# Moving six DMA transposes ahead of two weight loads in a vision-transformer block, with every engine's program put in a new order

## The chip, the core and the metric

The kernel runs on one core of one Trainium2 chip. The metric is the device time of one execution in microseconds (us). The engines are named as in the profile: PE is TensorE (PEld its weight loads), DVE is VectorE, ACT is ScalarE, POOL is GpSimd, and SP is SyncE, which here issues nearly all DMAs.

## The reference, cut to what matters

```python
h = patches(x) @ tok_W.T + b                 # 32 images, 3 channels, 112x112 pixels, 49 patches of 16x16, 256 features
a = layernorm(h)
pos_ret = (cos*cumsum(cos*(a@Wpv+bpv)) + sin*cumsum(sin*(a@Wpv+bpv))) / 16      # cos, sin of pos_phases
key     = pi * tanh(a@Wk+bk)
gate    = sigmoid(gelu([a, shift(a)]@Wg1+bg1) @ Wg2 + bg2)
kv_mem  = cumsum(cos/sin(shift(key)) * (a@Wkv+bkv) * gate)
kv_ret  = (cos(key)*kv_mem_cos + sin(key)*kv_mem_sin) / (sqrt(max(cumsum(gate),1)) * 16)
bw      = softmax(gelu(a@Wb1+bb1) @ Wb2 + bb2)
h  = h + a + (layernorm(bw0*pos_ret + bw1*kv_ret)*ln_g+ln_b) @ Wo + bo
t  = sign(w) * (abs(w) > 0.5*mean(abs(w)))   # ternary weights, for w_up [1024,256] and w_down [256,1024]
h  = h + rms(gelu(rms(layernorm(h)) @ t_up.T)) @ t_down.T
```

## The kernel before, in words

The 32 images are two halves of 16. Each half gives two groups of 8 images (392 tokens), so the groups 0 and 1 come from the first half and 2 and 3 from the second. `embed(g, j)` multiplies one sixth of the pixels (j = 0 to 5, two per colour channel) of group g with the patch weights: 6 matmuls on 392 columns. For the first half PE itself transposes the pixels (`x_transposes`). For the second half the transposition is done by DMA: ACT splits off the f16 heads of the pixels (`pixel_heads(c)`), DVE the f16 rests (`pixel_rests(c)`), and SP then issues for each channel c one DMA transpose of the heads into `x_h` and one of the rests into `x_l`. These overwrite the first half's pixels, so the heads' transpose also waits until `embed(0, j)` and `embed(1, j)` of this channel are done (semaphores `embedded[0]`, `embedded[1]`). `embed(2, j)` and `embed(3, j)` wait for both transposes of their channel (`x_flipped[c]`).

The two feed-forward weights `up_f` and `dn_f` (1 MB each) become ternary: ACT sums their magnitudes (`weight_sums(0)`, `weight_sums(1)`, L692), PE adds these over the partitions (`weight_means(n)`, L1558), DVE makes the thresholds (`thresholds(n)`, L1099 to L1101) and then `ternary_below(n)` (L1109) and `ternary(n)` (L1114), PE transposes (`ternary_to_F`, L1634) and ACT copies. The f32 parts of DVE's temporary `below` lie in `tokw_f`.

Per group there follow: `h_bias` (L658 on ACT, L1036 on DVE), `h_to_T` (L1507, transposes), `stats_h`, the power -0.5 on POOL (`pow_rstd`, L513), `h_offsets`, `normalise_h` (ACT, L668), `residual` and `biased_h` (DVE), `x1_to_F` (L1513), the projections (L1567), position terms and their prefix sums (`pos_terms` L1126, `scan_pos` L1175), keys, values and gates (`shifted_key_terms` L1165, `scan_kv` L1175), products on POOL (L526, L538), `pos_to_T`, `kv_to_T` (L1520), `blend`, `z_to_F` (L1526), `attention_out` (L1658), `second_residual`, `stats_h2`, `x2_to_F`, and the feed-forward part in four quarters q: `ffn_up(g, q)` (L1674), `ffn_gelus` and `hidden_heads` on ACT, `hidden_rests(g, q)` on DVE (L1250), `gram(g)` (L1687, the square sums of the hidden values) and `ffn_down(g, q)` (L1697). POOL's `weight_rests(b)` (L494) makes the low halves of the attention weights. `output_bias` (L1550 to L1553 on PE, L1090 and L1092 on DVE) folds ln_g, ln_b and Wo.

The order of the work is written out by hand: each engine's program is a list of calls, executed in that order, and semaphores hold an engine until its operands are there. Tables such as `UP_AT` say which of the four pairs of PSUM banks a result uses. PE's list has extra waits, which stand for PSUM banks that must be free. `keep_warm` and `fill_gap(at, n)` (L1453, L1458) are matmuls whose results nobody reads, n of them at a time. The part of SP's list around the change:

```python
for w, s, k, b in ((Wg1, ...), (Wpv, ...), (Wk, ...), (Wkv, ...), (Wb1, ...), (Wo, ...)):
    sp.dma_start(aw_f[...], ...)             # L417, six attention weights
sp.dma_start(up_f[...], w_up...)             # L419
sp.dma_start(dn_f[...], w_down...)           # L421
for c in range(C):                           # L429: heads, then rests, of each channel
    ...
```

Of the kernel before, what the change touches and what calls it, by code (L numbers as in the profile page):

```python
# [30 lines left out]
def vit_block_program(nc, x, tok_W, tok_b, phases, Wpv, bpv, Wk, bk, Wkv, bkv, Wg1, bg1, Wg2, bg2,  # L31
# [35 lines left out]
    with ExitStack() as ctx:  # L67
# [302 lines left out]
        TOKW_AT = (P23[:, 0, :], P67[:, 0, :], P45[:, 1, :])  # L370
        VEC_AT = P23[:, 0, :]
        TABLE_AT = P45[:, 1, :]
        BIAS_AT = P01
        THR_AT = (P67[:, 1, :], P01[:, 0, :])
        TERN_AT = (P23[:, 0, :], P23[:, 1, :], P23[:, 0, :], P23[:, 1, :])
        X_AT = (P01, P23, P45, P67, P23, P45)
        EMBED_AT = (P67, P01, P01, P67)
        HT_AT = (P23, P45, P45, P01)
        X1_AT = (P23, P45, P67, P23)
        G1_AT = (P23, P67, P23, P45)  # L380
        KEY_AT = (P67, P45, P01, P45)
        PV_AT = (P45, P01, P45, P67)
        KV_AT = (P23, P01, P01, P23)
        POS_AT = (P67, P67, P01, P45)
        KVT_AT = (P23, P67, P67, P01)
        Z_AT = (P45, P67, P67, P01)
        WO_AT = (P23, P01, P23, P01)
        X2_AT = (P45, P67, P23, P01)
        GRAM_AT = (P45, P45, P23, P01)
        DOWN_AT = (P01, P67, P45, P23)  # L390
        BH_AT = (P23[:, 0, :], P45[:, 0, :], P23[:, 0, :], P23[:, 0, :])
        GATE_AT = (P23[:, 0, :], P45[:, 1, :], P45[:, 0, :], P67[:, 1, :])
        LOGIT_AT = (P67[:, 1, :], P23[:, 0, :], P67[:, 0, :], P67[:, 0, :])
        UP_AT = ((P45, P01, P67, P23), (P45, P67, P23, P45), (P23, P45, P01, P23), (P01, P23, P67, P45))
# [6 lines left out]
        def _(sp):  # L401
# [12 lines left out]
            for w, s, k, b in ((Wg1, G1, 4, 0), (Wpv, PV, 2, 1), (Wk, KEY, 2, 1), (Wkv, KV, 2, 2), (Wb1, BH, 2, 2),  # L414
# [4 lines left out]
            sp.dma_start(up_f[:, :].rearrange("p (f d) -> p f d", f=FC),  # L419
                         w_up.rearrange("(f p) d -> p f d", p=128)).then_inc(up_loaded, 16)  # L420
            sp.dma_start(dn_f[:, :].rearrange("p (h f) -> p h f", h=DH),  # L421
                         w_down.rearrange("(h p) f -> p h f", p=128)).then_inc(dn_loaded, 16)
            for c in range(C):
                for piece, ready, count, dst in ((0, x_sorted[c], 2, x_h), (1, x_split[c], 1, x_l)):
                    sp.wait_ge(ready, count)
                    if piece == 0:
# [3 lines left out]
                                           pixel_pieces(c, piece)).then_inc(x_flipped[c], 16)  # L430
            out_v = out.rearrange("i l d -> (i l) d")
# [44 lines left out]
        def _(pool):  # L476
# [90 lines left out]
            weight_rests(0)  # L567
            pow_rstd(0)
            pow_rstd(1)
            bias_res(0)  # L570
            weight_rests(1)
            weight_rests(2)
            pos_products(0, 0)
            pos_products(0, 1)
            pos_sum(0)
            pow_rstd(2)
            pos_products(1, 0)
            pow_rstd(3)
            pos_products(1, 1)
            pow_gc(0)  # L580
# [3 lines left out]
            weight_rests(3)  # L584
            pos_sum(1)
            pow_gc(1)
            kv_products(1, 0)
            kv_products(1, 1)
            pos_products(2, 0)
            pos_products(2, 1)  # L590
            kv_sum(1)
            pow_z(0)
            pos_sum(2)
            pow_gc(2)
            kv_products(2, 0)
            pow_h2(0)
            pos_products(3, 0)
            pow_z(1)
            kv_products(2, 1)
            pos_products(3, 1)  # L600
            pos_sum(3)
            pow_h2(1)
            kv_sum(2)
            pow_gc(3)
            pow_z(2)
# [3 lines left out]
            kv_sum(3)  # L609
            pow_h2(2)  # L610
# [8 lines left out]
        def _(act):  # L619
# [212 lines left out]
            tokw_heads(2)  # L832
            x_heads(0, 0)
            sort_pixels(0, 1)
# [6 lines left out]
            pixel_heads(1)  # L841
            pixel_heads(2)
            phase_sines()
            h_bias(0)
            scale_weights(0)
            h_bias(1)
            weight_heads(0)
            weight_sums(0)
            weight_sums(1)
            normalise_h(0)  # L850
            normalise_h(1)
            scale_weights(1)
# [1089 lines left out]
```

## Time and profile before

| | us |
|---|---|
| median of 3 runs (lowest, highest) | 200.01 (199.88, 201.25) |
| the profiled execution | 199.59 |
| its span, first to last instruction | 197.8 |
| PE busy in the span | 187.6 (95%) |
| DVE busy | 165.3 (84%) |
| ACT busy | 126.7 (64%) |
| POOL busy | 95.0 (48%) |

The profiled execution takes 1.8 us more than its span, and is 0.4 us below the median. The busy shares are averages over stages with different limits. PE's busy time counts the matmuls whose results nobody reads. The granted TensorE clock is 1.00 of full speed (2.4 GHz) up to the last few microseconds.

### The profile page before, as it was taken

The numbers are of one execution on the slowest core, as the hardware profiler recorded it, in microseconds if no ns is written. First come the engines' busy times: TensorE is split into PE (matmuls) and PEld (weight loads), VectorE is DVE, ScalarE is ACT, GpSimd is POOL, SyncE is SP. The second block draws the span as 40 slices with busy tenths as digits, with TensorE's granted clock in tenths as the row PEclk, the third lists the DMA queues.
The fourth block names the chain that finished last, engine by engine and source line by source line (L and its number), as shares of the span: only waits on it lengthen the run. The fifth ranks groups of instructions, "written<-read, shape, count | busy, mean of one in ns | idle before, by whom it ended". The sixth has DMA issues, their size and how long they took to land.

```text
span 197.8 us, 3654 instructions
## 1 busy us (share of the span) xinstructions
PE 187.6 (95%) x1318; PEld 130.3 (66%) x1318; DVE 165.3 (84%) x385; ACT 126.7 (64%) x206; POOL 95.0 (48%) x67
## 2 busy tenths in 40 slices
PE   7799999899998999999999999899999999999991
PEld 2466567566665666665668767579859867875660
DVE  4277989799989999999999999999998879357333
ACT  0585799975486898966889494695177328637200
POOL 4012078174564873995798875990590033010020
PEclk9999999999999999999999999999999999999997
DMA  6999999990000000012221000000002000103002
GB/s 213 293 287 279 283 388 285 219 161 4 3 0 0 0 3 0 0 54 64 81 71 60 3 2 0 0 5 2 0 3 80 0 3 0 53 0 109 0 3 88
DMA packets 17710, 15.33 MB, mean 77 GB/s; under 512 B 10440, under 2 KB 16508, under 8 KB 17692
## 3 DMA queue, kind: packets, MB, share of 16 engines
q1 hardware_dynamic: 17396, 15.03, 28.2%
q8 instruction: 11, 0.18, 0.4%
q10 hardware_dynamic: 296, 0.06, 0.2%
q14 instruction: 7, 0.06, 0.1%
HBM read 9.47 MB, written 1.61 MB: 56 GB/s over the span
## 4 chain that ended last, share of the span: by engine, by line
PE 58%; DVE 18%; DMA 12%; issue 3%; SPq 3%; ACT 2%; POOL 1%; DVEq 0%
PE pair L1567 14%; PE pair L1697 11%; PE pair L1674 7%; DMA dn_f<-in_L_ffn_w_down_dram 6%; PE pair L1496 6%; PE pair L1687 6%; DMA arena<-in_x_dram 6%; DVE arena L1175 4%; DVE st L1050 3%; PE pair L1658 2%; PE pair L1520 2%; PE pair L1526 2%; DVE arena L1126 2%; SPq L417 2%; PE pair L1609 1%
## 5 line engine op out<-in xcount | busy, mean ns | idle before, releaser
L1567 PE MATMUL pair<-x_h,aw_h 128*128 128x392 f16 x88 | 29.3, 333 | 0.1
L1567 PE MATMUL pair<-x_h,aw_l 128*128 128x392 f16 x88 | 29.3, 332 | 0.0
L1567 PE MATMUL pair<-x_l,aw_h 128*128 128x392 f16 x88 | 29.2, 332 | 0.0
L1175 DVE TENSOR_TENSOR_SCAN arena<-inside,arena 128x784 f32<-128x784 f32 x16 | 28.8, 1813 | 0.0
L1496 PE MATMUL pair<-x_h,tokw_hl 128*128 128x392 f16 x96 | 25.2, 329 | 0.0
L1697 PE MATMUL pair<-dnT,arena 128*128 128x256 f16 (+1 forms) x208 | 24.9, 273 | 0.0
L801 ACT ACTIVATE pair<-pair 128x768 f32<-128x768 f32 (+1 forms) x16 | 13.0, 814 | 17.1 <-PE pair L1674 17.1
L1697 PEld LDWEIGHTS pair<-dnT,arena 128*128 128x128 f16 (+1 forms) x208 | 19.7, 98 | 4.0 <-issue 1.5
L1674 PE MATMUL pair<-x_h,upT 128*128 128x384 f16 (+1 forms) x64 | 21.1, 330 | 1.0 <-DVE arena L1165 0.9
L1674 PE MATMUL pair<-x_l,upT 128*128 128x384 f16 (+1 forms) x64 | 21.0, 329 | 0.0
L1250 DVE TENSOR_TENSOR arena<-pair,arena 128x768 f16<-128x768 f32 (+1 forms) x16 | 15.3, 968 | 4.5 <-ACT arena L808 4.4
L526 POOL TENSOR_TENSOR arena<-arena,table 128x784 f32<-128x784 f32 x8 | 14.9, 1864 | 6.9 <-DVE arena L1175 6.9
L1496 PE MATMUL pair<-x_l,tokw_hl 128*128 128x392 f16 x48 | 15.8, 329 | 0.0
L563 POOL TENSOR_TENSOR sr<-ss,p_half 128x3 f32<-128x3 f32 (+1 forms) x4 | 3.6, 890 | 22.6 <-DVE ss L1261 22.6
L555 POOL TENSOR_TENSOR zrs<-zve,p_minus_half 128x3 f32<-128x3 f32 (+1 forms) x4 | 4.2, 1043 | 20.4 <-DVE zve L1213 20.4
L1496 PEld LDWEIGHTS pair<-x_h,tokw_hl 128*128 128x128 f16 x96 | 9.5, 98 | 6.0
L808 ACT ACTIVATE arena<-pair 128x768 f16<-128x768 f32 (+1 forms) x16 | 13.0, 822 | 0.4
L1567 PEld LDWEIGHTS pair<-x_h,aw_l 128*128 128x128 f16 x88 | 8.6, 98 | 6.3
L1567 PEld LDWEIGHTS pair<-x_h,aw_h 128*128 128x128 f16 x88 | 8.6, 98 | 5.7 <-DVE x_h L1217 0.2
L1687 PE MATMUL pair<-arena 128*128 128x256 f16 (+1 forms) x104 | 12.3, 267 | 0.0
L1567 PEld LDWEIGHTS pair<-x_l,aw_h 128*128 128x128 f16 x88 | 8.6, 98 | 5.6 <-issue 0.2
L1687 PEld LDWEIGHTS pair<-arena 128*128 128x128 f16 (+1 forms) x104 | 9.3, 98 | 2.4 <-issue 1.1
(209 smaller groups left out, 463.9 us busy)
## 6 DMA issues: line engine op xcount, KB each, us to landing
arena<-in_x_dram SPq DMA_DIRECT2D x6, 784.0 KB, 7.7
up_f<-in_L_ffn_w_up_dram SPq DMA_DIRECT2D x1, 1024.0 KB, 10.3
dn_f<-in_L_ffn_w_down_dram SPq DMA_DIRECT2D x1, 1024.0 KB, 12.5
out_dram<-aw_f SPq DMA_DIRECT2D x4, 256.0 KB, 2.1
tokw_f<-in_L_tok_W_dram SPq DMA_DIRECT2D x1, 768.0 KB, 4.5
aw_f<-in_L_attn_Wg_dram SPq DMA_DIRECT2D x1, 512.0 KB, 8.0
out_dram<-aw_f SPq DMA_DIRECT2D x4, 128.0 KB, 2.7
aw_f<-in_L_attn_Wpv_dram SPq DMA_DIRECT2D x1, 256.0 KB, 7.6
```

The source lines that it names most:

```text
L526: nc.gpsimd.tensor_tensor(halves(m), halves(m), tab, ALU.mult).then_inc(pos_multiplied, 1)
L555: nc.gpsimd.tensor_tensor(zrs[:, g, 0:NTW[g]], zve[:, g, 0:NTW[g]], p_minus_half[:, 0:NTW[g]], ALU.pow).then_inc(zrs_done, 1)
L801: nc.scalar.activation(u, u, ACT.Gelu).then_inc(gelu_done, 1)
L808: nc.scalar.activation(ghl[:, 2 * q:2 * q + 2, 0, 0:TW[g]], UP_AT[g][q][:, :, 0:TW[g]], ACT.Copy).then_inc(g_head, 1)
L1050: ins = nc.vector.bn_stats(st[0:rows(t), t, :], src[0:rows(t), t * D:(t + 1) * D])
L1175: nc.vector.tensor_tensor_scan(m, inside[:, :], u, 0.0, ALU.mult, ALU.add).then_inc(done, 1)
L1250: nc.vector.tensor_tensor(ghl[:, 2 * q:2 * q + 2, 1, 0:TW[g]], UP_AT[g][q][:, :, 0:TW[g]], ghl[:, 2 * q:2 * q + 2, 0, 0:TW[g]], ALU.subtra ...
L1496: ins = mm(EMBED_AT[g][:, m, 0:TG].rearrange("p (w r) -> p w r", w=SIDE), w[:, j * D + m * 128:j * D + (m + 1) * 128], v[:, j, :].rearrang ...
L1567: ins = mm(images(o), w[:, at:at + 128], v, start=(n == 0), stop=(n == total - 1))
L1674: ins = mm(UP_AT[g][q][:, f % 2, 0:TW[g]], upT[:, k, f * 128:(f + 1) * 128], v[:, k, :], start=(i == 0), stop=(i == 2 * DH - 1))
L1687: ins = mm(o, v[:, 0, :], v, start=(f == 0 and t % 2 == 0), stop=(f == FC - 1 and t in (1, 2)))
L1697: ins = mm(wide(DOWN_AT[g])[0:n, t, :], ghl[:, f, a, t * 128:t * 128 + n], dnT[:, f, :], start=(f == 0 and a == 0 and t % 2 == 0), stop=(f ...
```

## The change

The loads of `up_f` and `dn_f` stand behind the six DMA transposes in SP's list, and no longer ahead of them. Since the ternary weights then come later, the lists of PE, DVE, ACT and POOL are in another order from start to end, with other PSUM banks and other waits for them. The operations themselves are the same, except for the matmuls that nobody reads: `keep_warm` issues 25 and no longer 26, `fill_gap` 6 and no longer 19.

```diff
-            sp.dma_start(up_f[:, :].rearrange("p (f d) -> p f d", f=FC),
-                         w_up.rearrange("(f p) d -> p f d", p=128)).then_inc(up_loaded, 16)
-            sp.dma_start(dn_f[:, :].rearrange("p (h f) -> p h f", h=DH),
-                         w_down.rearrange("(h p) f -> p h f", p=128)).then_inc(dn_loaded, 16)
             for c in range(C):
...
                     sp.dma_start_transpose(dst[:, PH * c:PH * (c + 1), :].rearrange("p k (w r) -> p (k w) r", w=SIDE),
                                            pixel_pieces(c, piece)).then_inc(x_flipped[c], 16)
+            sp.dma_start(up_f[:, :].rearrange("p (f d) -> p f d", f=FC),
+                         w_up.rearrange("(f p) d -> p f d", p=128)).then_inc(up_loaded, 16)
+            sp.dma_start(dn_f[:, :].rearrange("p (h f) -> p h f", h=DH),
+                         w_down.rearrange("(h p) f -> p h f", p=128)).then_inc(dn_loaded, 16)
...
-        UP_AT = ((P45, P01, P67, P23), (P45, P67, P23, P45), (P23, P45, P01, P23), (P01, P23, P67, P45))
+        UP_AT = ((P01, P23, P45, P01), (P45, P67, P45, P23), (P23, P01, P45, P67), (P01, P45, P67, P23))
```

On ACT `weight_sums(0)` moves behind `x1_heads(0)`, and `weight_sums(1)` behind `h_bias(2)`. On POOL `weight_rests(1)` and `weight_rests(2)` move ahead of `pow_rstd(0)`. On PE `output_bias` moves ahead of `h_to_T(0)`, and the second half's twelve `embed` calls, with `x1_to_F(0)` among them, follow directly on `h_to_T(1)`; `weight_means` and `ternary_to_F` come after them.

SP's list before, from the last attention weight on:

```order
11 L417 DMA aw_f<-in_L_attn_Wo_dram 128x2x256
12 L419 DMA up_f<-in_L_ffn_w_up_dram 128x8x256
13 L421 DMA dn_f<-in_L_ffn_w_down_dram 128x2x1024
14 L429 DMA_TRANSPOSE x_h<-arena 128x14x112 [waits embedded1,embedded0,x_sorted0]
15 L429 DMA_TRANSPOSE x_l<-arena 128x14x112 [waits x_split0]
```

and now:

```order
11 L417 DMA aw_f<-in_L_attn_Wo_dram 128x2x256
12 L425 DMA_TRANSPOSE x_h<-arena 128x14x112 [waits embedded1,embedded0,x_sorted0]
13 L425 DMA_TRANSPOSE x_l<-arena 128x14x112 [waits x_split0]
14 L425 DMA_TRANSPOSE x_h<-arena 128x14x112 [waits embedded1,embedded0,x_sorted1]
15 L425 DMA_TRANSPOSE x_l<-arena 128x14x112 [waits x_split1]
16 L425 DMA_TRANSPOSE x_h<-arena 128x14x112 [waits embedded1,embedded0,x_sorted2]
17 L425 DMA_TRANSPOSE x_l<-arena 128x14x112 [waits x_split2]
18 L427 DMA up_f<-in_L_ffn_w_up_dram 128x8x256
19 L429 DMA dn_f<-in_L_ffn_w_down_dram 128x2x1024
```

Each weight load now stands behind all waits of the transposes.

DVE's list before, from the offsets of group 0 to the first prefix sum (`scan_pos(0, 0)`, the last row; L1036 is `h_bias`, L1075 and L1070 the residuals, L1079 `x1_rests`):

```order
61 L1065 TENSOR_REDUCE nmr<-nr 98x4
62 L1099 TENSOR_REDUCE thr_sum<-pair 128x1
...
69 L1109 TENSOR_SCALAR tokw_f<-up_f,thr 128x2048
70 L1075 TENSOR_TENSOR res<-pair,ring_T 98x1024
71 L1070 TENSOR_TENSOR pair<-pair,bias_T 98x1024
72 L1114 SCALAR_TENSOR_TENSOR up_t<-up_f,thr,tokw_f 128x2048
73 L1079 TENSOR_TENSOR x_l<-pair,x_h 128x16x49
74 L1075 TENSOR_TENSOR res<-pair,ring_T 98x1024
75 L1109 TENSOR_SCALAR tokw_f<-dn_f,thr 128x2048
76 L1114 SCALAR_TENSOR_TENSOR dn_t<-dn_f,thr,tokw_f 128x2048
77 L1126 SCALAR_TENSOR_TENSOR arena<-pair,vec_s,table 128x392 x4
78 L1175 SCALAR_TENSOR_TENSOR arena<-inside,arena 128x784
```

and now:

```order
62 L1075 TENSOR_TENSOR res<-pair,ring_T 98x1024
63 L1079 TENSOR_TENSOR x_l<-pair,x_h 128x16x49
64 L1036 TENSOR_SCALAR hF<-pair,vec 128x7x56 x2
65 L1099 TENSOR_REDUCE thr_sum<-pair 128x1
...
69 L1109 TENSOR_SCALAR tokw_f<-up_f,thr 128x2048
70 L1114 SCALAR_TENSOR_TENSOR up_t<-up_f,thr,tokw_f 128x2048
...
74 L1109 TENSOR_SCALAR tokw_f<-dn_f,thr 128x2048
75 L1114 SCALAR_TENSOR_TENSOR dn_t<-dn_f,thr,tokw_f 128x2048
76 L1126 SCALAR_TENSOR_TENSOR arena<-pair,vec_s,table 128x392 x4
```

The thresholds of both weights stand behind the residuals and behind `h_bias(2)` and `h_bias(3)` (row 64), which before came after the first prefix sum.

DVE's list before, from `x2_rests(0)` (L1246) to the first three `hidden_rests` (L1250), with some rows left out:

```order
158 L1246 TENSOR_TENSOR x_l<-pair,x_h 128x768
159 L1225 SCALAR_TENSOR_TENSOR dn_f<-pair,zrs,dn_f 128x256 x3
160 L1165 TENSOR_TENSOR arena<-pair,key_c 128x784
...
168 L1165 TENSOR_TENSOR arena<-pair,key_s 128x784
169 L1250 TENSOR_TENSOR arena<-pair,arena 128x2x384
170 L1191 TENSOR_REDUCE kvw<-expo 128x3
171 L1250 TENSOR_TENSOR arena<-pair,arena 128x2x384 x2
```

and now:

```order
163 L1250 TENSOR_TENSOR arena<-pair,arena 128x2x384
164 L1165 TENSOR_TENSOR arena<-pair,key_c 128x784
165 L1250 TENSOR_TENSOR arena<-pair,arena 128x2x384
166 L1191 TENSOR_REDUCE kvw<-expo 128x4
167 L1144 TENSOR_REDUCE denom<-expo 128x4
168 L1175 SCALAR_TENSOR_TENSOR arena<-inside,arena 128x784
169 L1250 TENSOR_TENSOR arena<-pair,arena 128x2x384 x2
...
174 L1165 TENSOR_TENSOR arena<-pair,key_s 128x784
```

Two key products and one prefix sum (`scan_pos(3, 1)`) stand behind the first `hidden_rests` now, and before ahead of it.

## Rows read from the trace of the kernel before

**Rows 1.** Stretches: length, busy PE PEld DVE ACT POOL (instructions), clock, DMA share, GB/s.

```profile
28.90:36.40 7.50, 6.57 (x46) 5.22 (x44) 6.54 (x30) 7.35 (x20) 5.88 (x7) 1.00 1.18 293
...
45.90:128.80 82.90, 81.04 (x537) 53.98 (x534) 81.11 (x152) 61.78 (x99) 59.08 (x32) 1.00 0.07 20
128.80:193.60 64.80, 64.53 (x514) 49.16 (x514) 47.40 (x129) 32.51 (x49) 18.15 (x14) 1.00 0.06 20
```

**Rows 2.** The chain that ended last: start, duration, engine and line.

```profile
21.03 12.46 DMA dn_f<-in_L_ffn_w_down_dram
...
36.57 4.00 PE pair L1496 x24
...
136.50 2.62 PE pair L1687 x24
...
187.69 5.88 PE pair L1697 x48
```

**Rows 3.** PE in order of time, between the two halves' embeddings.

```profile
28.92 0.33 PE L1543 MATMUL pair<-ident,th_abs 98*128 98x98 f32 x2
...
31.22 1.03 PE L1550 MATMUL pair<-aw_f,lnbb 128*98 128x256 f32 x4
...
33.89 1.58 PE L1458 MATMUL pair<-ones 128*128 128x128 f32 x12
36.22 0.35 PE L1558 MATMUL pair<-abs_sum,ones 128*128 128x4 f32 x2 [0.75 <-ACT dn_t L692]
```

**Rows 4.** SP in order of time: its first and its last transpose.

```profile
25.68 4.77 SPq L429 DMA_TRANSPOSE x_h<-arena  x1
...
39.80 2.00 SPq L429 DMA_TRANSPOSE x_l<-arena  x1
```

**Rows 5.** Line L429: issue to landing of its six transposes.

```profile
DMA to landing us min/median/max: 3.9/5.5/9.2
```

**Rows 6.** DMA issues: KB each, median us to landing.

```profile
up_f<-in_L_ffn_w_up_dram SPq DMA_DIRECT2D x1, 1024.0 KB, 10.3
dn_f<-in_L_ffn_w_down_dram SPq DMA_DIRECT2D x1, 1024.0 KB, 12.5
...
aw_f<-in_L_attn_Wo_dram SPq DMA_DIRECT2D x1, 256.0 KB, 8.3
```

**Rows 7.** DVE in order of time, the instructions that change places.

```profile
36.61 0.16 DVE L1099 TENSOR_REDUCE thr_sum<-pair 128x1 f32<-128x4 f32 x1 [0.78 <-PE pair L1558]
...
36.94 1.28 DVE L1109 TENSOR_SCALAR tokw_f<-up_f,thr 128x2048 f16<-128x2048 f32 x1
...
41.01 2.93 DVE L1114 SCALAR_TENSOR_TENSOR up_t<-up_f,thr,tokw_f 128x2048 f16<-128x2048 f32 x1
...
53.29 0.91 DVE L1036 TENSOR_SCALAR hF<-pair,vec 128x392 f32<-128x392 f32 x1
...
55.04 1.78 DVE L1175 TENSOR_TENSOR_SCAN arena<-inside,arena 128x784 f32<-128x784 f32 x1
...
127.89 0.96 DVE L1165 TENSOR_TENSOR arena<-pair,key_s 128x784 f32<-128x784 f32 x1
128.77 0.95 DVE L1250 TENSOR_TENSOR arena<-pair,arena 128x768 f16<-128x768 f32 x1
```

**Rows 8.** POOL in order of time, two forms at two durations each.

```profile
31.01 2.13 POOL L494 TENSOR_TENSOR aw_l<-aw_f,aw_h 128x1024 f16<-128x1024 f32 x1 [0.38 <-ACT aw_h L705]
33.10 1.04 POOL L513 TENSOR_TENSOR nr<-ve,p_minus_half 98x4 f32<-98x4 f32 x1
...
43.13 2.80 POOL L494 TENSOR_TENSOR aw_l<-aw_f,aw_h 128x1024 f16<-128x1024 f32 x1 [1.34 <-ACT aw_h L705]
...
67.18 2.42 POOL L513 TENSOR_TENSOR nr<-ve,p_minus_half 98x4 f32<-98x4 f32 x1 [0.57 <-DVE nr L1060]
```

**Rows 9.** ACT in order of time, the two normalisations.

```profile
35.98 3.73 ACT L668 ACTIVATE ring_T<-pair,nmr,nr 98x256 f32<-98x256 f32 x8
```

**Rows 10.** The unread matmuls of L1458 after 60 us.

```profile
L1458 PE MATMUL pair<-ones x26: 272/275/377, 69.5 to 123.9; 128*128 128x128 f32 x26
```

More of the change, by code:

```diff
@@ L1302, in _ @@
             h_bias(1)
-            table_copy()
+            output_bias()
             stats_h(0)
             stats_h(1)
-            output_bias()
             h_offsets(0)
-            thresholds(0)
             h_offsets(1)
-            thresholds(1)
-            ternary_below(0)
             residual(0)
             biased_h(1)
+            residual(1)
+            x1_rests(0)
+            h_bias(2)
+            h_bias(3)
+            thresholds(0)
+            table_copy()
+            ternary_below(0)
             ternary(0)
-            x1_rests(0)
-            residual(1)
+            thresholds(1)
             ternary_below(1)
@@ L1752, in _ @@
-            embed(3, 3)
-            embed(2, 3)
+            embed(2, 4)
+            embed(3, 4)
+            embed(2, 5)
+            embed(3, 5)
             pe.wait_ge(x1_rest, 1)
+            weight_means(0)
+            phase_tables()
+            gate_hidden(0, 0)
+            pe.wait_ge(thr_done, 1)
+            blend_hidden(0)
+            pe.wait_ge(table_done, 1)
+            weight_means(1)
+            gate_hidden(0, 1)
+            pe.wait_ge(thr_done, 2)
             ternary_to_F(0, 0)
+            pe.wait_ge(bh_done, 1)
@@ new lines, in _ @@
+            pos_values(1)
+            pe.wait_ge(gh_done, 4)
+            key_phases(1)
+            pe.wait_ge(th_done, 2)
+            blend_hidden(1)
+            pe.wait_ge(u_pos_done, 4)
+            x1_to_F(2)
+            gate_logits(1)
+            pe.wait_ge(res_done, 3)
+            kv_values(1)
+            pe.wait_ge(res_done, 4)
+            pos_to_T(0)
+            pe.wait_ge(gate_done, 2)
+            kv_to_T(0)
+            key_phases(2)
+            pe.wait_ge(pos_scaled, 1)
+            pos_values(2)
@@ L1849, in _ @@
             ffn_up(0, 2)
-            pe.wait_ge(u_kv_done, 8)
+            pe.wait_ge(g_rest, 1)
             ffn_up(0, 3)
-            pe.wait_ge(g_rest, 1)
-            pos_to_T(3)
             pe.wait_ge(g_rest, 2)
             ffn_down(0, 0)
+            ffn_down(0, 1)
             pe.wait_ge(g_rest, 3)
             kv_to_T(2)
-            ffn_down(0, 1)
             ffn_down(0, 2)
+            gram(0, range(NQ))
+            pe.wait_ge(blend_done, 3)
+            x2_to_F(1)
+            pe.wait_ge(u_kv_done, 8)
```

520 lines of the change are left out of this document (240 added, 280 removed).

## The prediction

> **What bounds the kernel now.** I read the busy times by stretch first, then the chain of waits, then the engines in order of time wherever the chain changed engines. The stretches [rows 1] show three regimes. From 28.9 to 36.4 the DMA engines are full (share 1.18). From 45.9 to 128.8 PE and DVE are both full: DVE is busy 81.1 of 82.9 us, PE 81.0. But PE's figure holds unread matmuls: 26 records of L1458 after 60 us [rows 10], two per call, so 13 calls at some 0.26 us, 3.4 us. PE therefore does 77.6 us of useful work here and DVE 81.1, and DVE is the one that sets the pace. From 128.8 to 193.6 PE is busy 64.5 of 64.8 us while DVE has 17 us of air: PE is the bound, and what counts is only how much work PE still has when it gets there, and when. The end of the chain is that stretch [rows 2], and then a short tail.
>
> Before 46 us there is one hole. The second half's first `embed` starts at 36.4, right after `weight_means(1)`. That waited 0.75 us for ACT's sums of the second weight, behind 1.58 us of unread matmuls [rows 3], because the weight landed only after 12.46 us [rows 2]. The transposed pixels were no better: the first transpose is issued at 25.68 and, as the slowest of six, lands 9.2 us later, at 34.9 [rows 4, 5].
>
> **The front: what the change gives.** In the new lists PE goes from the first half's embeddings, done by 28.9, to `output_bias` and two `h_to_T`. From [rows 3], the tables and both `h_to_T` took 31.22 - 28.92 = 2.3 us with a short wait, of which 2.0 are the transposes, and `output_bias` 33.75 - 31.22 = 2.5. So the second half's embeddings can start at 28.9 + 2.5 + 2.0 = 33.4; the new order at the very start puts `sort_pixels` and `vector_columns` elsewhere and may give up to 0.6 us, I take 33.0. That is 3.4 us earlier than 36.4. Twenty-four matmuls take 4.00 us [rows 2], so an `embed` of six takes 1.0. Twelve of them and `x1_to_F(0)` (0.7) end at 33.0 + 12.0 + 0.7 = 45.7.
>
> Will the pixels be there? The heads' transpose of channel 0 has to wait for `embed(0, 1)`, which in the new list ends near 22.5, and then queues behind the attention weights. The last of these is issued just ahead of the first feed-forward load, which landed at 30.5 after 10.3 us and so was issued at 20.2; with 8.3 us [rows 6] it is in by about 28. The six took 11.6 us of full DMA engines before: from 33.5, when the second weight was in (21.03 + 12.46 [rows 2]), to some 45.1 (39.80 + 5.5 [rows 4, 5], less a little). That is 1.9 us each, so channel 0 is in by 28 + 3.9 = 31.9, channel 1 by 35.7, channel 2 by 39.6; they are needed at 33.0, 37.0 and 41.7. No wait, with about 1 us to spare each time.
>
> **The front: what it costs.** The weights are now last. SP issues the last transpose no sooner than six times 2.0 us after 22.5, plus what the full queue adds (the first took 4.77 to issue [rows 4]): 34.5 to 38.5. The weights then need the DMA time they had: 30.5 to 33.5 is 3.0 us for one. They land near 42.6 to 44.5 and 45.6 to 47.5, not at 30.5 and 33.5 [rows 6]. ACT's sums (2.5 us) of the first weight are done near 45.2 to 47.0, where PE wants them at 45.7. The thresholds are the more important thing: on DVE they stand behind `h_bias(3)`, which needs the last `embed` (45.7) and 0.91 us [rows 7], so DVE begins `thresholds(0)` at 46.6. At about this time before (45.9) DVE had already done `ternary_below(0)` and `ternary(0)` (1.28 and 2.93 us [rows 7]). What was cover for DVE, the wait for the pixels, is now idle: it has little to do between its statistics (done near 36) and 46.6 but the residuals.
>
> The normalisation of group 0 lies in that gap. POOL's `weight_rests(1)` and `(2)` now stand ahead of `pow_rstd(0)`: with 2.13 us for 1024 columns [rows 8] from 29.1 on, POOL reaches it at about 36, and it takes 1.04. Then 4 of the 8 normalisations (3.73 us for 8 [rows 9]), a wait for the second power, and 1.1 for the residual give `res_done` at 40.6. PE wants it at 41.0. Just covered.
>
> **DVE from there to the first hidden rests.** DVE paces this stretch, so I count its work in instructions. From `thresholds(0)` to the first `hidden_rests` the new list holds the same instructions as the old one from 45.9 to 128.77, with these differences. Added: `ternary_below(0)` 1.28, `ternary(0)` 2.93, two thresholds at 36.94 - 36.61 = 0.33 each, the table copy 0.36, a small one: 5.3. Gone from it: two `h_bias` 1.8, two key products at 0.96, one prefix sum 1.78 [rows 7]: 5.5. So 81.1 + 5.3 - 5.5 = 80.9 us of work. With no idle time the first `hidden_rests` starts at 46.6 + 80.9 = 127.5. With the 1.8 us of idle time that DVE had before [rows 1] it is 129.3. I take the middle, 128.4, against 128.77 before: 0.4 us early. So the late weights cost DVE nothing net, because 3.7 us of work has been pushed behind this point.
>
> **PE from there to the end.** The pushed work comes back between the quarters. Before, four `hidden_rests` were done 4.3 us after the first began. Now a key product (0.9) and a prefix sum (1.7) stand between them, one group of small factors less. With 0.9 for each rest: the second is done at 128.4 + 0.9 + 0.9 + 0.9 = 131.1, the third at 131.1 + 1.8 + 0.9 = 133.8. PE then goes: `ffn_down(0, 0)` and `(0, 1)` at 1.3 each to 133.7, `kv_to_T(2)` 0.7 to 134.5, `ffn_down(0, 2)` to 135.8, `gram(0)` 2.7 to 138.5. Before, `gram(0)` ended at 136.50 + 2.62 = 139.1 [rows 2], but with `pos_to_T(3)` (0.87) and `z_to_F(2)` (0.66) done as well, which are still to come now. Like for like it is 138.5 against 137.6: 0.9 us late. From there PE had 0.3 us of idle time in 64.8 before [rows 1], so the new order can only match it: I find no new wait above half a microsecond, since the rests of each quarter come one `ffn_up` ahead of PE, as before. The last `gram` ends one `ffn_down` later (1.96 of the 5.88 us that covered the factors before [rows 2]), which leaves 3.9 us for some 3 us of factors; no cost.
>
> The sum: +0.9 us, rounded to 1.0 with what the new bank waits may cost. Of the 3.4 us that PE gains at the front nothing is left, since DVE's pace eats it: PE has its new idle time as waits between 50 and 125 in place of 7 unread calls. On the profiled execution 199.59 + 1.0 = 200.6; on the median 200.01 + 1.0 = **201.0 us**.
>
> The bounds: DVE without idle time gives 0.9 less, with twice it 0.9 more, so 200.1 to 201.9 by this term alone.
>
> **The rivals.** First, a faster one: PE's lead holds. The forecast lets DVE's pace take all 3.4 us of it. If DVE has no idle time (0.9), the front is another 0.6 earlier, and the unread matmuls that are gone from this stretch (13 calls out, 6 in, so 1.8 us) were no waits for DVE but held PE up, the sum is 1.0 - 3.3 = -2.3: 197.7. For it speaks that PE has 3.4 us in hand at 46 us; against it that DVE is full for 81 of 83 us. Chance 0.20.
>
> Second, slower: the power on POOL is late. POOL takes 1.04 us for it at 33.10 but 2.42 at 67.18, and 2.80 in place of 2.13 for 1024 columns at 43.13 [rows 8]. If it draws the long values in its new place (0.7 for each of two rests and 1.4 for each of two powers, up to 3.5 us, less the 0.4 of cover), `x1_to_F(0)` holds PE with eight embeddings done and four to come. Everything behind, `h_bias(3)`, the thresholds, the 80.9 us, moves with it. It costs nothing up to 0.4 us of lateness and then 1:1: +1.0 + 2.5 = 203.5. Against it: DVE mostly reads PSUM there or idles. The Trainium skill ("SBUF — State Buffer", section "SBUF: two separate sides") has GpSimd and VectorE take an exclusive lock on a shared port pair for a whole instruction; by it the long rows are waits for DVE, and a DVE that idles in this gap would give the short ones. Chance 0.17.
>
> Third, slower: the weights land too late. If the transposes are issued at the pace of the first two before (4.77 and 3.58 us) rather than at 2.0, the first weight lands past 46, the sums end past 48.5, and DVE, which has nothing else it may do ahead of `thresholds(0)`, waits 2 us: 203.0. It decides from a landing at 44.0 on. The Trainium skill ("DMA: Bandwidth & Descriptors", section "Latency and other measured facts") gives 261 GB/s for a strided DMA transpose, which for 2.4 MB (six of 128 x 14 x 112 x 2 bytes) is an estimated 9.2 us and would bring the weights in 2.4 us sooner; the 11.6 us of this trace go ahead of it. Chance 0.10.
>
> Fourth, the change does not do what it says: the wait for `embed(0, j)` keeps the transposes so late that the second half starts at 36.4 anyway. Then all the cost and no gain: +3.4 on the above, 204.4. Chance 0.05, since the first half's last `embed` ends at 28.9.
>
> **How the numbers follow.** My forecast gets 0.48. A measurement of this kernel can tell about 1%, 2.0 us, from no change. Faster by more than that is the first rival, 0.20. The second to fourth are slower by more: 0.32. Within 1% is the forecast, 0.48. The range cuts half of the first rival and the last: 197.9 to 203.8.
>
> **What would show it.** In the profile after: the second half's first `embed` near 33.0 (a start at 36 is the fourth rival); `x1_to_F(0)` without a wait (a wait of over 1 us: second); `up_f` landed by 44.5 and the first L1099 at 46.6 (at 48.5: third); the first L1250 at 127.5 to 129.3; no idle time of PE above 0.5 us past 140. I am wrong if L1250 starts at the forecast time and the end still differs by over 1 us, or if DVE's busy time from its first threshold to its first L1250 is not 80.9 us within 1.

## The result, and the profile after

The changed kernel takes 201.17 us (median of 15 runs, 200.17 to 201.88) against 199.79 us for the kernel before in the same job (15 runs, 198.83 to 201.25). The ratio is 1.0079, with a 95% interval of 1.0058 to 1.0101: 1.4 us more (the difference of the medians), within the 1% that was called "no change". Executions over 1.5% above the fastest of their kernel are left out of the ratios. The profiled execution of the changed kernel took 200.89 us, with a span of 199.1; that of before took 199.59, with a span of 197.8.

The stretches, from the end of the first half's embeddings to the first threshold, from there to the first `hidden_rests`, and from there on (before, the middle stretch began at 45.9 us, which is not the first threshold but a place behind the first ternary weight; columns: length, busy PE, PEld, DVE, ACT, POOL, clock, DMA share, GB/s):

```profile
28.60:46.84 18.24, 17.50 (x110) 11.43 (x111) 13.32 (x34) 12.49 (x25) 11.33 (x7) 1.00 0.95 236
46.84:128.50 81.66, 76.27 (x512) 50.38 (x511) 79.38 (x156) 61.80 (x103) 52.85 (x28) 1.00 0.07 21
128.50:194.90 66.40, 65.62 (x519) 49.21 (x516) 50.70 (x131) 33.74 (x51) 20.08 (x15) 1.00 0.06 19
```

Before, DVE had 1.8 us of air in the long middle stretch [rows 1]; now it has 2.28, though its work there is less. PE has 5.39 us of air there and 1.5 us of unread calls, where it had 1.86 and 3.4. The third stretch is 1.6 us longer than its counterpart, and PE fills it all but for 0.78 us.

SP issues the transposes first, and the loads at the end:

```profile
22.62 4.88 SPq L425 DMA_TRANSPOSE x_h<-arena  x1
...
35.69 1.98 SPq L425 DMA_TRANSPOSE x_l<-arena  x1
37.72 1.05 SPq L427 DMA_DIRECT2D up_f<-in_L_ffn_w_up_dram  x1
38.82 0.64 SPq L429 DMA_DIRECT2D dn_f<-in_L_ffn_w_down_dram  x1
```

The first transpose is out 3.1 us sooner than before [rows 4], and the loads, with 6.0 and 8.7 us to landing, arrive last. PE in order of time, where the second half's pixels and then the weights are wanted:

```profile
31.19 1.91 PE L1507 MATMUL pair<-ident,hF 128*98 128x128 f32 x16
...
40.90 0.84 PE L1513 MATMUL pair<-ident,ring_T 98*128 98x98 f32 x8
...
46.45 0.36 PE L1558 MATMUL pair<-abs_sum,ones 128*128 128x4 f32 x2 [0.73 <-ACT up_t L692]
```

`h_to_T` ends at 33.1, and the embeddings follow with no wait, nor does `x1_to_F(0)` have one: the 3.3 us at the front are really won. `weight_means(0)` then waits 0.73 us for ACT's sums of the first weight. ACT shows why: it sat idle until that weight landed, and again for the second.

```profile
43.74 0.63 ACT L692 ACTIVATE up_t<-up_f 128x512 f16<-128x512 f32 x1 [1.15 <-DMA up_f<-in_L_ffn_w_up_dram]
...
47.53 0.63 ACT L692 ACTIVATE dn_t<-dn_f 128x512 f16<-128x512 f32 x1 [0.39 <-DMA dn_f<-in_L_ffn_w_down_dram]
```

DVE in order of time, from the first threshold to the quarter in which PE takes over:

```profile
46.84 0.16 DVE L1099 TENSOR_REDUCE thr_sum<-pair 128x1 f32<-128x4 f32 x1 [0.17 <-PE pair L1558]
...
48.75 2.35 DVE L1114 SCALAR_TENSOR_TENSOR up_t<-up_f,thr,tokw_f 128x2048 f16<-128x2048 f32 x1
...
56.11 2.23 DVE L1126 SCALAR_TENSOR_TENSOR arena<-pair,vec_s,table 128x392 f32<-128x392 f32 x4 [0.98 <-PE pair L1567]
58.70 0.97 DVE L1172 TENSOR_TENSOR_SCAN x_l<-inside,x_l 128x392 f32<-128x392 f32 x1 [0.36 <-ACT x_l L758]
59.59 3.45 DVE L1175 TENSOR_TENSOR_SCAN arena<-inside,arena 128x784 f32<-128x784 f32 x2
62.95 0.96 DVE L1079 TENSOR_TENSOR x_l<-pair,x_h 128x784 f16<-128x784 f32 x1
...
128.50 0.95 DVE L1250 TENSOR_TENSOR arena<-pair,arena 128x768 f16<-128x768 f32 x1
130.24 0.95 DVE L1250 TENSOR_TENSOR arena<-pair,arena 128x768 f16<-128x768 f32 x1
132.94 1.79 DVE L1250 TENSOR_TENSOR arena<-pair,arena 128x768 f16<-128x768 f32 x2
```

Two of DVE's waits stand right behind the ternaries: 0.98 us for `pos_values(0)` and 0.36 us for the gates. The second weight has a share in the first of them. ACT's wait of 0.39 us for it makes what ACT does next late, and PE, ahead of `pos_values(0)`, waits 0.17 us for the second sums and 0.30 us for ACT's `gelu_bh(0)` (L721):

```profile
50.24 0.36 PE L1558 MATMUL pair<-abs_sum,ones 128*128 128x4 f32 x2 [0.17 <-ACT dn_t L692]
...
53.39 0.62 PE L1634 MATMUL pair<-ident,up_t 128*128 128x128 f16 x8 [0.30 <-ACT x_l L721]
```

The first `hidden_rests` starts at 128.50, hardly sooner than before [rows 7], and the second, third and fourth are spread by a key product and a prefix sum, as the new list has it. The chain that ended last passes through `gram(0)` and PE's last calls:

```profile
136.11 2.62 PE pair L1687 x24
138.73 1.31 PE pair L1526 x12
...
190.96 3.93 PE pair L1697 x32
```

`gram(0)` ends at 138.73, 0.4 us sooner than before [rows 2], but with 1.5 us of PE's work still to come that was done by then before.

### The profile page after: what moved, and what is told of

Read it like the earlier page. It is cut to its first block, busy times and chain, and to the rows that moved or that the text cites. A ratio compares the mean times of both kernels' runs of the same rounds, so it can differ in the third digit from the quotient of the medians.

```text
span 199.1 us, 3606 instructions
## 1 busy us (share of the span) xinstructions
PE 185.4 (93%) x1291; PEld 126.9 (64%) x1291; DVE 164.0 (82%) x385; ACT 127.1 (64%) x206; POOL 94.5 (47%) x67
## 4 chain that ended last, share of the span: by engine, by line
PE 39%; DVE 28%; ACT 8%; SPq 8%; issue 8%; DMA 4%; ACTq 2%; DVEq 0%
PE pair L1697 10%; SPq L425 7%; DVE arena L1175 7%; PE pair L1674 6%; PE pair L1687 6%; DMA dn_f<-in_L_ffn_w_down_dram 4%; PE pair L1567 3%; PE pair L1496 3%; DVE arena L1126 3%; PE pair L1658 2%; PE pair L1526 2%; PE pair L1481 2%; DVE arena L1165 2%; DVE pair L1151 2%; DVE st L1050 2%
## 5 line engine op out<-in xcount | busy, mean ns | idle before, releaser
L526 POOL TENSOR_TENSOR arena<-arena,table 128x784 f32<-128x784 f32 x8 | 17.0, 2131 | 28.1 <-DVE arena L1175 28.1
L1175 DVE TENSOR_TENSOR_SCAN arena<-inside,arena 128x784 f32<-128x784 f32 x16 | 28.2, 1785 | 0.0
L1496 PE MATMUL pair<-x_h,tokw_hl 128*128 128x392 f16 x96 | 24.4, 329 | 0.0
L1250 DVE TENSOR_TENSOR arena<-pair,arena 128x768 f16<-128x768 f32 (+1 forms) x16 | 15.1, 968 | 2.6 <-ACT arena L808 2.5
L538 POOL TENSOR_TENSOR arena<-arena,key_c 128x784 f32<-128x784 f32 x4 | 9.7, 2425 | 6.7 <-DVE arena L1175 6.7
```

Source lines behind the costliest of these rows:

```text
L526: nc.gpsimd.tensor_tensor(halves(m), halves(m), tab, ALU.mult).then_inc(pos_multiplied, 1)
L538: nc.gpsimd.tensor_tensor(halves(m), halves(m), key[g % 2][:, :, :, 1:PADL], ALU.mult).then_inc(kv_multiplied, 1)
L1175: nc.vector.tensor_tensor_scan(m, inside[:, :], u, 0.0, ALU.mult, ALU.add).then_inc(done, 1)
L1250: nc.vector.tensor_tensor(ghl[:, 2 * q:2 * q + 2, 1, 0:TW[g]], UP_AT[g][q][:, :, 0:TW[g]], ghl[:, 2 * q:2 * q + 2, 0, 0:TW[g]], ALU.subtra ...
L1496: ins = mm(EMBED_AT[g][:, m, 0:TG].rearrange("p (w r) -> p w r", w=SIDE), w[:, j * D + m * 128:j * D + (m + 1) * 128], v[:, j, :].rearrang ...
```

## The experiments

All ran beside the kernel before; ratios are to it, with 95% intervals. The changed kernel itself is 1.0079; where a run is set against it in microseconds, that is the difference of the two ratios times 199.8 us, and it carries both intervals, of which that of the changed kernel alone is 0.4 us to either side.

**e1: the old issue order in the new lists.**

```diff
-            (six transposes) ; up load ; dn load
+            up load ; dn load ; (six transposes)
```

> The changed kernel's lists on all engines, but SP issues the two weight loads ahead of the transposes, as before: only the DMA part of the change is undone. If what matters is when DVE gets to its first threshold (46.84 in the changed kernel), the second half's embeddings start at 36.4 and not at 33.1, h_bias(3) and the thresholds move with them, 3.2 us, and the time is 201.2 + 3.2 = 204.4 us. If the new order of the lists alone explains the changed kernel's time, and the transposes' place does nothing, it is 201.2.

Measured: 204.77 us, ratio 1.0260 (1.0225 to 1.0295). PE's largest wait between 28 and 50 us:

```profile
PE pair L1496 <- DMA x_l<-arena: 3.8, 1, 3.8
```

In the new lists the second half needs its pixels early; without the move it waits 3.8 us for them. While PE waits, its clock falls to near its lower level (1.2 of 2.4 GHz), here in the window from 35 to 40 us, clock 0.52:

```profile
35.00:40.00 5.00, 3.22 (x10) 1.49 (x11) 2.85 (x12) 3.10 (x7) 3.60 (x4) 0.52 1.14 226
```

So the move of the transposes is worth 3.6 us within these lists, what the clock costs included, and the fourth rival (it does nothing for them) is out.

**e2: the move in the old lists.** The kernel before, with the two loads behind the transposes and nothing else.

> The kernel before with only SP's list changed: the loads behind the transposes, every other list as before. There weight_means(1) stands ahead of the second half's first embed on PE. In the changed kernel the second weight's sums ended at 50.1; with them embed starts at 50.4 in place of 36.4, and the DVE-paced theory gives 199.8 + 14 = 213.8 us (a little less if the idle time absorbs some, not under 210). If the late weights were hidden by other work, it stays under 203.

Measured in one execution: 213.22 us, 13.7 more. DVE stands still at the two thresholds, which its old list has ahead of everything from the second half's pixels, 13.75 us in all:

```profile
46.56 0.16 DVE L1099 TENSOR_REDUCE thr_sum<-pair 128x1 f32<-128x4 f32 x1 [11.24 <-PE pair L1558]
49.55 0.16 DVE L1099 TENSOR_REDUCE thr_sum<-pair 128x1 f32<-128x4 f32 x1 [2.51 <-PE pair L1558]
```

Neither half of the change stands alone. The new lists without the move cost 5.2 us against the kernel before (e1), the move without the new lists 13.7, and both together 1.4.

**e3: more work on DVE behind the first threshold.**

```diff
             table_copy()
+            (wait for the thresholds) ; the comparison of ternary_below(0), once more
             ternary_below(0)
```

> The changed kernel with ternary_below(0) executed twice on DVE (1.28 us more, same result, no other engine touched). If DVE paces the stretch from its first threshold to its first hidden_rests, the 1.3 us reach the end nearly in full: 202.2 to 202.5 us. If PE bounds the kernel throughout and DVE has air, 201.2.

Measured: 202.12 us, ratio 1.0120 (1.0075 to 1.0166). That is 0.8 us over the changed kernel for 1.28 us of work, and the two intervals overlap, so it is not told from nothing. The six executions fall in two: two with a mean granted clock of 0.996 and 1.000 took 200.80 and 201.05 us, four at 0.988 to 0.992 took 202.10 to 203.57. The profiled one is of the second kind, and its front shows why. PE waited 1.94 us for DVE up to 10.97 us (1.36 in the changed kernel), and then its clock was low. The rows are of the changed kernel and of e3:

```profile
12.00:14.00 2.00, 2.00 (x18) 1.56 (x17) 0.88 (x2) 2.00 (x5) 0.41 (x1) 1.00 0.93 247
```

```profile
12.00:14.00 2.00, 2.00 (x11) 1.70 (x10) 1.13 (x3) 1.89 (x5) 0.60 (x1) 0.50 0.90 262
```

`h_to_T` then began at 32.53 instead of 31.19. In this trace `pos_terms(0)` and the count's scan no longer wait (they start at 57.42 and 59.58), but a PE that is late from the start would also have taken such waits away, as e11 shows below for `pos_terms(0)`. That part of the added work filled DVE's waits is likely, and not shown.

**e4: without the unread calls.** `fill_gap(P23[:, 1, :], 6)` is taken out of PE's list.

> The changed kernel without the six unread calls ahead of attention_out(1) (1.5 us of PE at 121.8 to 123.1). If DVE paces PE there, PE reaches the next wait earlier and the time stays at 201.2 within 0.3. If these calls hold PE up, as the faster rival assumed of such calls, it is 199.7.

Measured: 201.09 us, ratio 1.0074 (1.0045 to 1.0103): no difference. The trace shows that this is no proof of their being idle filler. Without them PE waits for DVE's normalised pixels, and then runs slower; after, and e4:

```profile
123.13 0.27 PE L1658 MATMUL pair<-aw_h,tokw_hl 128*128 128x256 f16 x1
```

```profile
122.55 0.40 PE L1658 MATMUL pair<-aw_h,tokw_hl 128*128 128x256 f16 x1 [1.08 <-DVE x_h L1217]
122.74 0.42 PE L1658 MATMUL pair<-aw_h,x_h 128*128 128x256 f16 x1
...
120.00:125.00 5.00, 3.64 (x23) 2.64 (x23) 4.97 (x11) 1.70 (x5) 4.96 (x3) 0.70 0.00 0
```

The granted clock is 0.70 over those 5 us, and a matmul takes 0.42 us instead of 0.27. The 1.5 us of unread calls stand in a wait of 1.08 us and keep the clock up. In this execution that cost 1.0 us at DVE, which waited for these matmuls at 126.10; in the median gain and cost are equal. Two of the twelve executions, not in the ratio, took 203.45 and 205.71 us at mean clocks of 0.983 and 0.975; none of the changed kernel's fifteen took over 201.88. So the unread calls may guard against such executions; two are too few to say. The first rival's assumption, that such calls held PE up, is not borne out for these six. The seven that the change took out of this stretch were not tested.

**e5 and e6: five unread calls (1.3 us) on PE, early or late.**

```diff
+            fill_gap(KEY_AT[1][:, 0, :], 5)          # e5
             key_phases(1)
...
+            fill_gap(UP_AT[2][0][:, 0, :], 5)        # e6
             ffn_up(2, 0)
```

> The changed kernel with five unread calls (1.3 us of PE) set ahead of key_phases(1), near 73 us, where PE has waits of 3.1 us ahead of it between 70 and 85. If DVE paces the middle, PE only comes later to waits that it has anyway: 201.2 within 0.3. If PE bounds the kernel throughout: 202.5.

> The changed kernel with the same five unread calls (1.3 us of PE) set ahead of ffn_up(2, 0), near 163 us. If PE is the bound past 130, they reach the end in full: 202.5. If DVE paces the kernel to its end: 201.2.

Measured: e5 201.15 us, ratio 1.0099 (1.0078 to 1.0121); e6 202.09 us, ratio 1.0145 (1.0118 to 1.0172). At 73 us the 1.3 us cost 0.4 us over the changed kernel, with intervals that overlap, so anything from nothing to about 1.0; at 163 us they cost 1.3 us, all of it. In e5 one wait of PE for DVE's residual shrinks; the rows are those of after and of e5:

```profile
PE pair L1567 <- DVE res L1075: 1.3, 1, 1.3
```

```profile
PE pair L1567 <- DVE res L1075: 0.2, 1, 0.2
...
91.14 0.22 DVE L1137 TENSOR_SCALAR powers<-pair,small 128x3 f32<-128x3 f32 x1 [0.76 <-PE pair L1621]
```

It was not free: a new wait of 0.76 us appears on DVE 18 us later. So PE had about a microsecond of slack near 73 us and none at 163. At one place in each, both regimes of the prediction stand.

**e7: `pos_values(0)` sooner.** It goes from behind `ternary_to_F(0, 1)` to behind `gate_hidden(0, 1)`, into bank pair P01; `scan_pos(0, 0)` goes ahead of `count_scan(0)`; `key_phases(0)` and `tanh_key(0)` go ahead of the last ternary transpose and its copy.

> The changed kernel with the two waits of DVE behind ternary(1) removed by order alone: pos_values(0) goes to another PSUM bank and directly behind gate_hidden(0, 1), ahead of ternary_to_F; DVE does scan_pos(0, 0) ahead of count_scan(0); key_phases(0) goes ahead of ternary_to_F(1, 1) on PE, and tanh_key(0) ahead of its copy on ACT. DVE waited 0.98 and 0.36 us there. If each microsecond of DVE counts in this stretch, it gives 1.1 (x1_rests(1) is then held by PE and ACT): 200.1 us. If the late weights cost nothing through DVE, 201.2.

Measured: 202.25 us, ratio 1.0146 (1.0121 to 1.0170). A miss: 1.3 us slower than the changed kernel, where 1.1 faster was expected. The wait at `pos_terms(0)` did go, and it began at 54.91. But other waits came for it:

```profile
59.60 1.84 DVE L1172 TENSOR_TENSOR_SCAN x_l<-inside,x_l 128x392 f32<-128x392 f32 x1 [0.78 <-ACT x_l L758]
61.36 1.76 DVE L1175 TENSOR_TENSOR_SCAN arena<-inside,arena 128x784 f32<-128x784 f32 x1
64.18 0.97 DVE L1079 TENSOR_TENSOR x_l<-pair,x_h 128x784 f16<-128x784 f32 x1 [1.07 <-ACT x_h L674]
```

PE did the same work in another order, so the ternary's transposes, and behind them the gates and `x1_to_F(1)`, came later: the gates at 58.32 instead of 57.43, `x1_heads(1)` at 63.33 instead of 62.08. DVE has two inputs from PE and ACT here that are both just in time, and I had looked at one. `x1_rests(1)` starts at 64.18 instead of 62.95.

**e8: the first weight ahead of everything.** The up load stands ahead of the six transposes and the dn load behind them; `weight_sums(0)`, `weight_means(0)`, `thresholds(0)` and both steps of the first ternary move into the gap before 46 us; e7's orders are kept.

> The order between the two kernels: SP issues the first weight, then the six transposes, then the second weight; thresholds(0), ternary_below(0) and ternary(0) go into the gaps that DVE has between 36.5 and 44.8, weight_sums(0) into ACT's gap ahead of normalise_h(0), on top of the orders of the run with pos_values(0) early. The transposes and the second half's embeddings start some 1.5 us later. If only DVE's start counts, DVE is at pos_terms(0) at 53.2 and not 56.1, and the time is 198.3 us. If the PE's chain up to x1_to_F(1), which now starts 1 us later, holds DVE as well, the gain is eaten: 200.2 to 201.2.

Measured: 203.90 us, ratio 1.0222 (1.0193 to 1.0251): another miss. The first ternary was done by 42.7, and DVE reached `pos_terms(0)` at 54.00, 2.1 us sooner than in the changed kernel. It then waited 2.52 and 1.93 us, for PE had lost more: its embeddings waited 1.12 us for the pixels and 0.50 for the thresholds that now stand among them. e7's orders, kept here, cost 1.3 us by themselves, so 1.5 us is left for the moves of e8.

```profile
33.92 0.34 PE L1496 MATMUL pair<-x_h,tokw_hl 128*128 128x392 f16 x1 [1.12 <-DMA x_l<-arena]
36.81 0.34 PE L1496 MATMUL pair<-x_h,tokw_hl 128*128 128x392 f16 x1 [0.50 <-DVE thr L1101]
...
65.03 0.97 DVE L1079 TENSOR_TENSOR x_l<-pair,x_h 128x784 f16<-128x784 f32 x1 [1.93 <-ACT x_h L674]
```

**e9: the first weight between the pixels of channels 1 and 2.** Only SP's order is changed.

> The changed kernel with the first feed-forward load issued between the transposes of channels 1 and 2; no list changed. In the changed kernel PE waits 0.7 to 1.2 us (0.73 in its own trace, 0.93 and 1.18 in two runs with the same program up to there) for ACT's sums of this weight, with its embeddings done at 45.7. Theory A (what sets the start of the long DVE stretch is the landing of the first weight): it lands some 3.8 us sooner, near 40.5, the wait goes, and channel 2's pixels, some 3 us later (42.6 where embed(2, 4) wants them at 41.7), cost about 1 us at PE: the two cancel and the time is that of the changed kernel, 201.2 (ratio 1.007), with the wait moved from L1558 to L1496. Rival B (the pixels have slack, only the weight was late): 200.4 (1.004). Rival C (the DMA engines give the pixels nothing while the weight passes and DVE is full anyway): 202.5 (1.015).

Measured: 202.96 us, ratio 1.0176 (1.0135 to 1.0216). The size is that of rival C, the mechanism that of theory A, mis-sized: the pixels came 2.45 us late, not 1 (line numbers of this kernel are one higher here). The clock made the wait dearer: behind it, from 46 to 48 us, it was 0.50, and the first threshold came 4.0 us later than in the changed kernel, though the weight was there in time.

```profile
44.22 0.34 PE L1497 MATMUL pair<-x_h,tokw_hl 128*128 128x392 f16 x1 [2.45 <-DMA x_l<-arena]
...
46.00:48.00 2.00, 2.00 (x7) 0.91 (x6) 0.00 (x0) 0.00 (x0) 0.00 (x0) 0.50 0.10 39
...
50.85 0.17 DVE L1100 TENSOR_REDUCE thr_sum<-pair 128x1 f32<-128x4 f32 x1
...
65.50 0.96 DVE L1080 TENSOR_TENSOR x_l<-pair,x_h 128x784 f16<-128x784 f32 x1
```

e1, e8 and e9 say one thing. The DMA engines are full or nearly so until 43 to 45 us in every order (share 0.98 in the changed kernel from 35 to 45 us, 1.08 and 1.14 in the two halves of that stretch before, 1.13 from 43 to 45 us in e9, 0.79 in e8 and 0.63 in e1). Moving a load in this queue only chooses who gets its bytes last.

**e10: half of each feed-forward weight.** The loads bring half the bytes; POOL fills the other halves with 0.01 at 2.8 to 4.6 us. Every instruction of PE, DVE and ACT is the same. The output is that of other weights.

> The changed kernel with only half of each feed-forward weight loaded (the other halves are filled with 0.01 on POOL at 3 to 6 us, so the output is not the reference's); all instructions of PE, DVE and ACT as before. About 1.5 us fewer of transfer for each load. Theory A (the weights' landing holds PE by 0.7 to 1.2 us, and through pos_values(0) DVE, whose waits between its first threshold and x1_rests(1) are 0.76 to 1.34 us): the first weight lands near 42, no wait at L1558, the first threshold stays at 46.7 (h_bias(3)), pos_terms(0) starts near 55.2, x1_rests(1) 0.5 to 0.9 us sooner, and so the end: 200.5 (ratio 1.0035). Theory B (DVE's work alone sets the stretch, its waits there are covered by what comes after): 201.2 (1.007).

Measured: 199.59 us, ratio 1.0020 (0.9990 to 1.0050): 1.2 us less than the changed kernel, somewhat more than the 0.7 that I expected. In its trace the means of both weights are computed with no wait, and DVE runs without a wait from the first threshold to `x1_rests(1)` (line numbers are two higher here):

```profile
46.89 0.28 PE L1560 MATMUL pair<-abs_sum,ones 128*128 128x4 f32 x2
...
47.87 0.16 DVE L1101 TENSOR_REDUCE thr_sum<-pair 128x1 f32<-128x4 f32 x1
...
56.09 2.22 DVE L1128 SCALAR_TENSOR_TENSOR arena<-pair,vec_s,table 128x392 f32<-128x392 f32 x4
58.25 0.98 DVE L1174 TENSOR_TENSOR_SCAN x_l<-inside,x_l 128x392 f32<-128x392 f32 x1
...
62.50 0.96 DVE L1081 TENSOR_TENSOR x_l<-pair,x_h 128x784 f16<-128x784 f32 x1
```

From threshold to `x1_rests(1)` it takes 62.50 - 47.87 = 14.63 us; the changed kernel takes 62.95 - 46.84 = 16.11, of which 1.34 are the two waits. This trace does not show by itself that fewer bytes took the waits away. Its front was as late as e3's, with the clock at 0.50 from 12 to 14 us and `h_to_T` at 32.53. e11 has whole weights and the same late front, has no wait at the means or at `pos_terms(0)` either, and starts `x1_rests(1)` at 62.48; e4, with whole weights and an early front, starts it at 62.50. What speaks for the late bytes is the 1.2 us between the medians, with intervals that do not overlap, and the waits in the changed kernel's own trace. So most of the difference to the kernel before hangs on the late bytes; through which wait they act is argued, not shown.

**e11: less work on DVE behind the first threshold.** `ternary_below(0)` does half the columns; POOL clears the other half near 26 us. This changes half of one ternary weight.

> The changed kernel with ternary_below(0) on half the columns, 0.64 us less work on DVE right behind the first threshold (the other half keeps zeros, so the output is not the reference's; POOL writes them near 26 us, where it idles). Theory A (DVE waits for pos_values(0) by 0.4 to 1.0 us there, so that work cut ahead of it is only turned into waiting): pos_terms(0) starts where it did, the wait grows by 0.64, and the time is that of the changed kernel, 201.2 (ratio 1.007). Theory B (DVE's work paces every part of the stretch, as the prediction counted it): 0.64 us less, 200.5 (1.0038).

Measured: 200.58 us, ratio 1.0061 (1.0033 to 1.0089). It lies between the two theories, and its interval holds both. Neither it nor e3 tells how much of the work here is hidden.

**The string behind it.** What ties these kernels together is one row in each profile, the second L1079, `x1_rests(1)`. With its start and the span read from each:

| kernel | x1_rests(1) | span | difference |
|---|---|---|---|
| changed | 62.95 | 199.1 | 136.2 |
| e1 | 67.60 | 203.8 | 136.2 |
| e3 | 63.83 | 200.3 | 136.5 |
| e7 | 64.18 | 200.1 | 135.9 |
| e8 | 65.03 | 201.0 | 136.0 |
| e9 | 65.50 | 201.6 | 136.1 |
| e10 | 62.50 | 198.6 | 136.1 |
| e11 | 62.48 | 198.6 | 136.1 |
| e5, e4, e6 (PE changed behind it) | 63.04, 62.50, 63.35 | 200.0, 199.7, 200.7 | 137.0, 137.2, 137.4 |

Starts spread over 5.1 us while the difference stays within 0.6 us, in all eight kernels with nothing changed behind that row. Whatever the front wins or loses by `x1_rests(1)` reaches the end 1:1; the last three carry their own PE edits on top. One execution each, and single executions differ: the changed kernel, e4, e5 and e6 have the same program up to this row and start it at 62.50 to 63.35. A difference below some 0.9 us at this row is therefore not to be read from one execution. `h_to_T` begins anywhere from 30.88 (e4) to 32.08 us (e6) in these four, and at 32.53 in e3, with the same program ahead of it and the low clock at its front.

## Why the prediction was right, and the step that missed

The time was forecast at 201.0 and measured at 201.17; +1.0 was forecast on the profiled execution's own time and +1.3 found (200.89 - 199.59).

- *The embeddings start at 33.0, with their pixels there.* 33.1, no wait. e9 shows how thin the cover is: one load ahead of channel 2 costs 2.45 us.
- *The weights land at 42.6 to 44.5 and 45.6 to 47.5.* ACT starts on them at 43.74 and 47.53, the second at the edge.
- *`x1_to_F(0)` at 41.0, just covered.* 40.90, no wait. POOL took its short values, 1.04 and 1.02 us for the two powers. The second rival, and with it the rule of the Trainium skill ("SBUF — State Buffer", section "SBUF: two separate sides") as I applied it to this gap, gave nothing here: beside the first power DVE was at its statistics, which read PSUM, and beside the second it idled; by that rule, as the prediction read it, an idle DVE leaves POOL the short value. The rule has its row in e7: there POOL's product ran from 58.90 to 60.61, and the count's scan, begun at 59.60, took 1.84 us instead of 0.97. With an exclusive lock it would be 1.01 of waiting and 0.97 of work, 1.98 in all, 0.14 over what was measured: near enough to agree.
- *The first threshold at 46.6.* 46.84, of which 0.17 is a wait.
- *DVE's work from there to the first `hidden_rests` is 80.9 us, within 1.* This step failed: it was 79.38, 1.5 us off, and by the sign that the prediction set itself its account of DVE was wrong. The instructions are the ones I counted. `ternary(0)` took 2.35 us, not the 2.93 it had before [rows 7]; before, a product on POOL ran from 39.43 to 41.79 across its start at 41.01, and now POOL is idle from 45 to 50 us; the four scans of the count took 0.99 us each on average, not 1.10; the thirteen long scans 1.786, not 1.818. That is 0.58 + 0.45 + 0.42 = 1.45 us. I had priced moved work at the duration of its old place.
- *DVE's idle time there is 0.9 us, at most 1.8.* Also wrong: 2.28. The prediction named the time at which PE would want ACT's sums, 45.7, and the time at which they would be ready, 45.2 to 47.0, and then went on with `h_bias(3)` as the more important thing. Both are late together: the 0.73 us that PE lost there came back as part of the 0.98 us at `pos_terms(0)`. The other part is the second weight's, which the prediction had at the edge and gave no price: in e4, e5 and e6 PE lost more at the first sums (1.18, 0.93 and 0.82 us), but nothing waited for the second weight, and `pos_terms(0)` waited 0.39 to 0.40 us. e10 takes half of the bytes away and with them 1.2 us of the median.
- *The first `hidden_rests` at 128.4.* 128.50. The two errors, 1.5 us less work and 1.4 us more idle time, cancel. The number was right by luck: its two terms for DVE were both off.
- *The second rest done at 131.1, the third at 133.8, `gram(0)` at 138.5.* 131.2, 133.9 and 138.73.
- *PE has no new idle time past 140.* 0.17 us in 54.9, and before 0.16 in 53.6. e6 confirms at 163 us that PE's work there costs 1:1.

Of the rivals, the first (197.7) asked for a DVE without idle time and for unread calls that had held PE up; the trace refutes the first (2.28 us of idle time), and e4 speaks against the second, for the six calls that are left. The third (weights too late, 203.0, deciding from a landing at 44.0) came close: the landing was at 43.74 here, and at up to 44.71 in e6. Its cause, weights that land late, makes up most of the measured loss by e10's median. Its path was another: DVE waited 0.17 us at the threshold, where the rival had 2, and 1.34 us behind the ternaries. The estimate beside it, from the 261 GB/s that the Trainium skill ("DMA: Bandwidth & Descriptors", section "Latency and other measured facts") gives, had the weights 2.4 us sooner; the first came at 43.74, within the 42.6 to 44.5 that the forecast gave.

Not settled: why e4's median came out even though the clock fell in the profiled execution, what share of work behind the first threshold is hidden (e3, e11), and through which wait the late bytes reach the end (e10). A version that beats the kernel before was not found; e7, e8 and e9 each moved the late piece elsewhere.

## What to carry to other kernels

When the DMA engines are full to a certain moment, changing the order of loads only changes which consumer is last: price the new last one, through every engine that passes its lateness on. A wait that you have computed but called minor has to be followed to the engine that sets the pace before it is dropped. Look for the instruction behind which all variants run as one string (here `x1_rests(1)`): its start tells what an edit ahead of it does, if the difference is larger than the scatter of single executions (here 0.85 us). And before a trace is read against another, compare the granted clock in their first microseconds: the profiled executions of three of these kernels started 1.3 us late behind a low clock, and one of them, e3, has nothing changed ahead of that place.

## What the hardware showed that I had not expected

- A wait of PE costs more than its length. In e4 a wait of 1.08 us was followed by a dozen matmuls of 0.42 us each instead of 0.27, at a granted clock of 0.70 over that 5 us window; in e1 the window with the wait had 0.52; in e9 the clock was 0.50 from 46 to 48 us behind a wait of 2.45 us.
- The length of a wait alone does not tell whether the clock falls behind it. Ahead of 11 us PE waited 1.94, 1.83 and 1.90 us for DVE in e3, e10 and e11, and the clock was 0.50 from 12 to 14 us in each; it waited 1.86 and 2.03 us there in e8 and e9, and the clock stayed at 1.00.
- The same program's front differs from one execution to the next: with the first transpose issued at 22.61 to 22.63 us in each, the up load was issued at 37.72 (changed), 37.08 (e4), 38.05 (e5) and 38.66 (e6).
- In these four the first transpose behind the attention weights holds SP's queue for 4.59 to 5.80 us, each later one for 1.47 to 2.33.
